# Two chained cross-attention layers: the layer-1 weight loads and splits at other places in the instruction queues

## The diff under test

Nothing is added and nothing removed. In the SyncE queue the load of Wk goes from the end of unit 9 to the end of unit 10, that of Wv from behind to ahead of the two reciprocal stores of unit 13, and that of Wq from the end of unit 13 to unit 14, behind the load of x for unit 16. On ScalarE the rounding of Wq goes from behind to ahead of the exp S(14, 1) and the copy beside it. On GpSimd the split of Wo goes between the two parts of `normalise` of unit 17, and the memset of `stage` from unit 19 to the end of unit 17.

```diff
@@ scalar, even u
                     split_x(u + 2)
+                    if u == NCH - 2:
+                        weight_hi("Wq", 1)
                     S(u, 1)
                     v_half_copy(w)
-                    if u == NCH - 2:
-                        weight_hi("Wq", 1)
                     S(u, 2)
@@ gpsimd, odd u
                     normalise(u - 1, 0)
+                    if u == NCH + 1:
+                        weight_lo("Wo", 1)
                     normalise(u - 1, 1)
                     if u == NCH + 1:
-                        weight_lo("Wo", 1)
-                    if u == NCH + 3:
                         pool.wait_ge(w_lo["Wo"], 2)
                         pool.memset(stage[:, :, :], 0.0).then_inc(nulls, 1)
@@ sync, even u
                     sums(v, 2)
                     load_x(u + 2)
+                    if u == NCH - 2:
+                        weight_load("Wq", 1)
                     values(u + 1)
...
                     load_x(u + 3)
+                    if u == NCH - 6:
+                        weight_load("Wk", 1)
@@ sync, odd u
                     for r in range(3):
                         natural(v, r)
+                    if u == NCH - 3:
+                        weight_load("Wv", 1)
                     put_recips(v, 0)
                     put_recips(v, 1)
-                    if u == NCH - 3:
-                        weight_load("Wv", 1)
                     if u < NU - 1:
                         values(u + 1)
...
                     store(z)
                     if u < NU - 1:
                         sums(u, 0)
-
-                    if u == NCH - 7:
-                        weight_load("Wk", 1)
-                    if u == NCH - 3:
-                        weight_load("Wq", 1)
                     if u == NCH - 1:
                         weight_load("Wo", 1)
```

## The computation

```
q = x @ Wq            # 20 heads of 16
k = ctx @ Wk ; v = ctx @ Wv
p = softmax(q k^T / sqrt(16))
x = (p v) @ Wo + bias + x
```

## The kernel as it stood

| | |
|---|---|
| median of 3 runs | 965.8 us (958.0 to 969.82) |
| the profiled execution | 958.0 us, span 956.1 us |
| TensorE (PE) busy | 906.9 us, 95% |
| weight loads of TensorE (PEld) busy | 697.1 us, 73% |
| VectorE (DVE) busy | 685.6 us, 72% |
| ScalarE (ACT) busy | 539.8 us, 56% |
| GpSimd (POOL) busy | 399.1 us, 42% |
| mean granted TensorE clock | 0.973 of full speed |

### One profiled run, no edit

The page is one execution under the profiler, slowest core; times in us unless marked ns, Lnnn a source line. Parts: engine busy times, 40 slices in busy tenths (PEclk is TensorE's granted clock), DMA queues, the critical chain, the costliest instruction groups (busy, mean ns, idle before and its releaser), DMA issues.

```text
span 956.1 us, 30505 instructions
## 1 busy us (share of the span) xinstructions
PE 906.9 (95%) x12730; PEld 697.1 (73%) x12730; DVE 685.6 (72%) x1223; ACT 539.8 (56%) x547; POOL 399.1 (42%) x227
## 2 busy tenths in 40 slices
PE   6787999999999999999899999999999999999796
PEld 4675777768777777877677787877878777776564
DVE  4665686776778677776767878776877868677556
ACT  3254556655665655565565666566655655666541
POOL 3413354344635334373643456364343635332213
PEclk8897999999999999999999999999999999999987
DMA  7203344534444553446445445544544444444431
GB/s 213 82 2 84 88 127 122 145 94 114 120 134 130 146 147 96 121 110 177 124 123 149 103 109 137 134 126 120 142 103 116 117 134 130 121 119 101 108 77 66
DMA packets 80534, 112.56 MB, mean 118 GB/s; under 512 B 21200, under 2 KB 37878, under 8 KB 80400
## 3 DMA queue, kind: packets, MB, share of 16 engines
q1 hardware_dynamic: 80400, 110.62, 43.4%
HBM read 60.24 MB, written 22.24 MB: 86 GB/s over the span
## 4 chain that ended last, share of the span: by engine, by line
PE 46%; DMA 18%; SPq 16%; DVE 8%; issue 6%; ACT 4%; POOL 1%; DVEq 0%; ACTq 0%; POOLq 0%
PE pR L289 17%; PE pR L410 8%; PE pA L357 6%; DMA X<-y 6%; SPq L1264 6%; DMA X<-in_xT 5%; PE pR L344 5%; DMA y<-X 4%; ACT P L681 3%; DMA out<-X 3%; SPq L1271 3%; SPq L1234 3%; PE pA L363 2%; DVE Oraw L919 2%; SPq L1295 2%
## 5 line engine op out<-in xcount | busy, mean ns | idle before, releaser
L681 ACT ACTIVATE P<-pA 77x2048 f32<-77x2048 f32 x160 | 300.0, 1875 | 184.7 <-PE pA L363 184.6
L904 DVE TENSOR_REDUCE Mx<-pR 128x4 f32<-128x308 f32 (+1 forms) x480 | 259.3, 575 | 36.7 <-PE pR L344 33.7
L1127 POOL TENSOR_TENSOR On<-On,OS 128x1024 f32<-128x1024 f32 (+1 forms) x62 | 112.5, 1835 | 309.3 <-DMA OS<-rd 309.1
L289 PE MATMUL pR<-XS,Wq 128*128 128x512 f32 x638 | 167.8, 402 | 2.7 <-issue 1.6
L289 PE MATMUL pR<-OS,Wo 128*128 128x512 f32 x638 | 168.6, 403 | 1.8 <-DVE OS L960 1.0
L410 PE MATMUL pR<-P,VA 77*17 77x256 f32 x2480 | 160.7, 391 | 1.9 <-issue 1.1
L344 PE MATMUL pR<-KH,QH 32*128 32x154 f32 x1280 | 138.1, 295 | 18.5 <-ACT P L681 11.8
L344 PEld LDWEIGHTS pR<-KH,QH 32*128 32x128 f32 x1280 | 97.3, 187 | 78.0 <-issue 42.8
L357 PE MATMUL pA<-QH,KH 32*77 32x256 f32 x1280 | 147.8, 296 | 0.1
L1092 POOL TENSOR_TENSOR XS<-X,XS 128x1024 fp32r<-128x1024 f32 x31 | 74.0, 2386 | 152.8 <-ACT XS L575 152.8
L357 PE MATMUL pA<-QL,KH 32*77 32x256 f32 x1280 | 137.6, 279 | 0.0
(11 more groups left out here) (148 smaller groups left out, 1185.1 us busy)
## 6 DMA issues: line engine op xcount, KB each, us to landing
On<-Oraw SPq DMA_DIRECT2D x248, 64.0 KB, 2.7
OS<-rd SPq DMA_DIRECT2D x62, 256.0 KB
C<-in_cT SPq DMA_DIRECT2D x16, 616.0 KB, 7.8
X<-in_xT SPq DMA_DIRECT2D x16, 512.0 KB
y<-X SPq DMA_DIRECT2D x16, 512.0 KB, 4.1
X<-y SPq DMA_DIRECT2D x16, 512.0 KB
out<-X SPq DMA_DIRECT2D x15, 512.0 KB, 4.1
X<-in_xT SPq DMA_DIRECT2D x16, 256.0 KB
```

The source lines that it names most:

```text
L289: f = pe.matmul(p[:, :], W[:, k, c0:c0 + 128], S[:, s, :], start=(i == 0), stop=(i == len(pairs) - 1))
L681: act.activation(P[0:L, i % PR, :, :], pA[0:L, :, :], ACT.Exp, scale=float(D) ** -0.5).then_inc(p_done, 1)
L904: dve.tensor_reduce(Mx[:, :].rearrange("p (j i) -> p j i", j=4)[:, j:j + banks, i:i + 4], pR[:, bank:bank + banks, 0:2 * LK].rearrange("p ...
L1127: pool.tensor_tensor(On[rows, blocks, :], On[rows, blocks, :], OS[rows, blocks, :].bitcast(F32), ALU.mult).then_inc(o_mul, 1)
```

## Measured

Change in run time: +0.57%.

| | before | after |
|---|---|---|
| median of 20 runs each | 964.07 us (958.0 to 969.82) | 969.45 us (962.29 to 976.46) |
| ratio | | 1.0057, 95% interval 1.0038 to 1.0078 |
| profiled execution, span | 958.0, 956.1 us | 965.67, 963.8 us |
| TensorE busy, mean granted clock | 906.9 us, 0.973 | 906.5 us, 0.973 |
| VectorE waiting in front of the reciprocal of the last sums (L931) | 6.9 us in 12 times | 10.5 us in 13 times |

The change costs 5.4 us, 0.57%, clear of the noise. Single executions of the same kernel lie up to 12 us (before) and 14 us (after) apart. The profiled execution of before is its fastest, so traces differ by more than the medians do.

What follows compares the result with a forecast made beforehand. The prediction took TensorE's own work as the bound. With -1.1 us given back, -1 and +1.2 it put the change at about -0.5 us of 965.8, forecasting 965.3 us, range 959 to 970.

Steps and rivals of the forecast that it cites:

- moving the Wk load by half a chunk touches nothing that TensorE waits for: Wk load, moved half a chunk: claimed to touch nothing TensorE waits for, with no term in the forecast's sum.
- the sum: Whole kernel: -1.1 given back, -1 and +1.2, taken as about -0.5 us of 965.8.
- the earlier load of Wv frees 1.1 us: Wv load issued about 1.3 us earlier in SyncE's queue: TensorE's idle gap at 438.06, about 1.1 us, can close.
- a gain there is given back at the x tile: First x tile of layer 1: a TensorE 1.1 us ahead waits there instead, as ScalarE waits 3.62 us for x.
- x may land up to 1 us sooner: Layer change: Wq's load goes behind the x load instead of 3 us ahead, so x may land up to 1 us sooner.
- The rounding of Wq ahead of the exp: ScalarE: rounding Wq first pushes the exp back 1.2 us, mostly hidden in TensorE's 1.57 us idle until Wq is split.
- The feared way to a slower kernel: Wq behind 768 KB of x lands some 12 us later, ScalarE stands 3.5 us ahead of the exp; about 969 us.
- the split of Wo and the memset on GpSimd touch nothing: GpSimd: moving the memset and the Wo split by some us touches nothing that TensorE waits for.

## Afterwards

### Why the prediction was wrong

The prediction was 0.5 us faster, 965.3 us; measured were 5.4 us slower, 969.45 against 964.07 us, ratio 1.0057. The direction was missed. That the time still lay in the range of 959 to 970 us is luck: the range was as wide as the scatter of single executions, and no mechanism behind it is the one that cost the time.

The step that failed is the one that moving the Wk load by half a chunk touches nothing that TensorE waits for; its cost stood in the sum as nothing. Nobody needed Wk for another 57 us (issued at 353.49, rounded at 410.89), but others stand behind it in the queue. This is the main cause: the load of Wk, 640 KB, went directly behind the load of an x tile and ahead of the small SBUF transfers in which VectorE's softmax sums travel. In the unit behind it VectorE waited 3.57 us in place of 0.38 for an 8 KB gather, TensorE stood 2.63 us, what followed ran for nearly 4 us at a mean granted clock of 0.57, and the unit took 28.31 us in place of 23.80. Four such loads at that place made the kernel 13.9 us slower (ratio 1.0143), the same four at the old place did not slow it (0.997), and with only the Wk load put back the change cost 0.07% (interval 0.9985 to 1.003). The Wk load moved alone was within the scatter of the times, 0.9991 (0.9959 to 1.0023; over all its executions the median was 968.2 against 966.0 us), with its unit 2.7 us longer in the trace.

What made the gather late was one transfer ahead: the last third of x, 256 KB with an outer size of 2. In the kernel before, while it drained alone, the 16 DMA engines were busy for 0.13 on average, which is 2.1 of them. The Trainium skill ("DMA: Bandwidth & Descriptors", section "Why a DMA increments its semaphore by 16 and not by 1") says that the number of engines of a transfer is the largest up to 16 that divides its slowest dimensions, which gives two here; the trace agrees, with that share of 0.13, at 51 GB/s. The same page (section "Queues, rings and completion order") says that each engine takes its ring in order. By that rule the weight's share on those two engines waits for x, and the gather for both. The run with that x transfer split into two of 64 partitions bears this out: four weight loads at the new place of Wk then gave 951.11 us, against 948.62 without them and 965.6 for the kernel before; without the split, four such loads cost 13.9 us.

Point by point, the rest:

- The sum does not follow from its terms. A gain of 1.1 us given back, 1 us gained and 1.2 us lost make +0.2 us; with all of the 1.2 us hidden they make -1 us. The -0.5 us is a choice between the two.
- That the earlier load of Wv frees 1.1 us is open. ScalarE no longer waited 1.68 us for it, TensorE's wait of 1.08 us was gone, and the unit took 24.87 in place of 25.44 us. But in kernels with this load at its old place ScalarE's wait came out anywhere from nothing to 1.9 us and the unit at 24.46 to 26.36 us, and the Wv part was not run alone.
- That a gain there is given back at the x tile fits: ScalarE waited 3.54 us there, before 3.62.
- That x may land up to 1 us sooner with Wq behind it did not happen. It was used 10.3 us after its issue (443.23 to 453.50), before 10.05 us (442.44 to 452.49).
- The rounding of Wq ahead of the exp: TensorE's idle time before the scores and before the projection was 1.19 + 1.57 us and became 2.58 us in one piece, so the 1.2 us were hidden, as forecast. Not forecast was the clock. Before, it stayed at 1.00; after, it was 0.82 over the 4 us in which the single long wait ended and 0.76 over the next 4 us, and the unit was 1.0 us longer. That 1.0 us is not priced by these traces: with this part left out, the unit took 32.87 to 36.70 us. The Wq part alone gave 1.0015 (0.9987 to 1.0042).
- The feared way to a slower kernel was Wq landing some 12 us after its issue, ScalarE standing 3.5 us for it, and 969 us in all. Wq did land that late, 11.1 us after its issue (444.25 to 455.34), but x held ScalarE until 453.50 anyway and Wq made it wait only 0.36 us. That 969 us is close to the measured 969.45 us is luck.
- That the split of Wo and the memset on GpSimd touch nothing is open: alone they gave 1.0027 (0.9996 to 1.0059), and the longer unit 18 appears in a kernel without them too (32.69 us). Together with the Wv and Wq parts, with only the Wk load put back, they gave 1.0007 (0.9985 to 1.003).

### What to carry to other kernels

When a large transfer moves in a queue, ask who is issued behind it in the next 10 us (here 5.1 us behind it) and who awaits that in order, not only who needs the large one. Look for stretches in which something is awaited while the DMA engines' mean busy share is about 0.1: a transfer with a small outer size may then be draining on one or two engines while whatever is issued later waits behind it. Here, loading that third of x by two transfers of 64 partitions made the kernel 1.6% faster (948.62 against 965.6 us, ratio 0.9843). If one unit's loss is smaller than the scatter of the times, put the cost in four places and compare with the same work at four harmless ones.

### What the runs showed of the hardware

- The granted clock follows neither the sum of TensorE's waits nor the length of one alone. Two waits of 1.19 and 1.57 us, 3 us of work apart, left it at 1.00. Waits of 2.58 and 2.63 us were followed by means of 0.76 to 0.82 over stretches of 4 us. One of 2.28 us left it at 1.00, and yet with one of 2.02 us it was 0.70 and then 0.87 over the two stretches of 4 us from the one in which the wait ended.
- VectorE's subtraction with two SBUF operands (L960), 0.69 us at its shortest, stretches until GpSimd's subtraction is done. In the kernel after it began during GpSimd's memset and ended 0.54 us behind the end of the operation after the memset (561.91 + 3.27 = 565.18, against 562.28 + 2.36 = 564.64):

```profile
561.15 1.17 POOL L1173 MEMSET stage<- 128x1280 f32 x1
562.28 2.36 POOL L1134 TENSOR_TENSOR OS<-On,OS 128x1024 fp32r<-128x1024 f32 x1
```

```profile
561.91 3.27 DVE L960 TENSOR_TENSOR OS<-On,OS 64x512 fp32r<-64x512 f32 x1 [1.16 <-ACT OS L702]
```

  The same end, 0.54 to 0.56 us behind GpSimd's subtraction, is at the same place in the traces of five other kernels, three of which have no memset there. The Trainium skill ("SBUF — State Buffer", section "Who interferes with whom") says that a VectorE instruction with two SBUF inputs contends with a GpSimd instruction that reads SBUF and not with one that only writes it. That VectorE waits for GpSimd's subtraction agrees. The same section says that the order of issue decides who blocks; by its record VectorE began 0.37 us before that subtraction, during the memset, and still ended behind it. Why is open; records of GpSimd are rough.
- Three more loads of 640 KB at the ends of units 3, 5 and 7, into a buffer that nobody reads there, cost nothing, and the kernel was even 0.3% faster (interval 0.9942 to 0.9998). The reason was not looked for.
